# 16-bit halves of f turned by DMA transposes instead of TensorE, and two more PSUM banks for y

**Trace summary.** One profiled execution on the slowest core, in us unless ns is written; L12 is line 12 of the kernel. 1 busy time (PEld: TensorE's weight loads), 2 busy tenths in 40 slices (PEclk: granted clock), 3 DMA queues, 4 the chain that ended last, 5 costly groups with the idle time before them and its releaser, 6 DMA issues.

```text
span 1966.6 us, 58923 instructions
## 1 busy us (share of the span) xinstructions
PE 1906.7 (97%) x21198; PEld 1704.2 (87%) x21198; DVE 1549.0 (79%) x2425; ACT 1262.0 (64%) x2179; POOL 1067.2 (54%) x1261
## 2 busy tenths in 40 slices
PE   1999999999999999999999999999999999999997
PEld 1888888888888888888888888988888988888986
DVE  6878778877788878887878878888788887888754
ACT  1666666666666666666666666666666666666663
POOL 4555555555555455555555555555555555555551
PEclk9999999999999999999999999999999999999999
DMA  7366666666666666666666666666666666666633
GB/s 247 109 212 212 220 219 209 221 210 223 219 209 211 220 224 216 212 209 222 224 214 212 211 222 224 211 213 211 224 213 218 215 213 224 211 212 219 216 113 132
DMA packets 237424, 411.68 MB, mean 209 GB/s; under 512 B 7648, under 2 KB 237280, under 8 KB 237408
## 3 DMA queue, kind: packets, MB, share of 16 engines
q1 hardware_dynamic: 237408, 411.47, 62.0%
HBM read 205.92 MB, written 205.52 MB: 209 GB/s over the span
## 4 chain that ended last, share of the span: by engine, by line
PE 96%; DVE 2%; issue 1%; ACT 1%; ACTq 0%; SPq 0%; POOL 0%; DMA 0%; DVEq 0%; POOLq 0%
PE f_bank L765 10%; PE y_banks L765 10%; PE y_banks L766 9%; PE ft_banks L814 9%; PE y_banks L767 9%; PE f_bank L766 9%; PE f_bank L767 9%; PE even_bank L829 6%; PE even_bank L830 6%; PE even_bank L831 6%; PE odd_bank L831 3%; PE odd_bank L829 3%; PE odd_bank L830 3%; DVE stats L571 1%; PE small_bank L783 1%
## 5 line engine op out<-in xcount | busy, mean ns | idle before, releaser
L347 POOL TENSOR_TENSOR x_lo<-x_ring,x_hi 128x448 fp32r<-128x448 f32 x896 | 936.3, 1065 | 764.2 <-ACT x_hi L467 759.8
L698 DVE SCALAR_TENSOR_TENSOR x_ring<-y_banks,bfuse,x_ring 128x896 f32 (+3 forms) x512 | 522.2, 1030 | 227.7 <-PE y_banks L767 227.7
L571 DVE BATCH_NORM_STATS2 stats<-x_ring 128x6 f32 (+1 forms) x896 | 512.8, 613 | 2.1 <-DMA x_ring<-in_x_dram 2.1
L467 ACT ACTIVATE x_hi<-x_ring 128x448 fp32r (+1 forms) x896 | 462.8, 566 | 0.0
L829 PE MATMUL even_bank<-band_hi,ft_hi 128*128 128x96 f16 (+3 forms) x3136 | 407.5, 203 | 0.0
L830 PE MATMUL even_bank<-band_lo,ft_hi 128*128 128x96 f16 (+3 forms) x3136 | 405.4, 202 | 0.0
L831 PE MATMUL even_bank<-band_hi_down,ft_lo 128*128 128x96 f16 (+3 forms) x3136 | 403.5, 201 | 0.0
L829 PEld LDWEIGHTS even_bank<-band_hi,ft_hi 128*128 128x128 f16 x3136 | 296.8, 98 | 91.3 <-issue 91.3
L689 DVE SCALAR_TENSOR_TENSOR ft_lo<-ft_hi,ft_banks 128x896 f16<-128x896 f16 x224 | 241.7, 1079 | 169.2 <-ACT ft_hi L484 169.2
L765 PE MATMUL f_bank<-x_hi,wn_hi 128*128 128x448 f32 (+1 forms) x896 | 351.4, 392 | 5.4 <-POOL wn_lo L382 5.4
L765 PE MATMUL y_banks<-o_hi,wfuse_hi 128*128 128x448 f32 x898 | 350.0, 390 | 5.8 <-DVE o_lo L682 2.9
(11 more groups left out here) (109 smaller groups left out, 2978.9 us busy)
## 6 DMA issues: line engine op xcount, KB each, us to landing
x_ring<-in_x_dram SPq DMA_DIRECT2D x224, 896.0 KB, 6.2
out_dram<-x_ring SPq DMA_DIRECT2D x224, 896.0 KB, 4.5
wconv_raw<-in_L_conv_W_conv_dram SPq DMA_DIRECT2D x1, 256.0 KB
wfuse_raw<-in_L_conv_W_fuse_dram SPq DMA_DIRECT2D x1, 128.0 KB
bfuse<-in_L_conv_b_fuse_dram SPq DMA_DIRECT2D x2, 0.5 KB
taps_row<-in_L_conv_wck_dram SPq DMA_DIRECT2D x2, 0.0 KB
taps_row<-in_L_conv_bck_dram SPq DMA_DIRECT2D x2, 0.0 KB
bconv<-in_L_conv_b_conv_dram SPq DMA_DIRECT2D x1, 0.5 KB
```

The costliest lines, as they stand in the source:

```text
L347: pool.tensor_tensor(x_lo[:, s, t, 0:CHUNK], x_ring[:, t, bass.ds(at, CHUNK)], x_hi[:, s, t, 0:CHUNK].bitcast(F32), ALU.subtract).then_inc ...
L467: nc.scalar.activation(x_hi[:, small_slot(j), t, 0:CHUNK], x_ring[:, t, bass.ds(at, CHUNK)], ACT.Copy).then_inc(xh_ready, 1)
L571: ins = nc.vector.bn_stats(stats[:, t, bass.ds(BN * k, BN)], x_ring[:, t, bass.ds(at, CHUNK)])
L698: ins = nc.vector.scalar_tensor_tensor(xs, y_pair[:, :, lo:hi], bfuse[:, h:h + 1], xs, ALU.add, ALU.add)
```

**Old kernel.**

| | before |
|---|---|
| time, median of 3 runs | 1967.09 us |
| time of the profiled execution | 1968.43 us |
| its span in the trace | 1966.6 us |
| TensorE busy (matmul) | 1906.7 us, 97% |
| VectorE busy | 1549.0 us, 79% |
| ScalarE busy | 1262.0 us, 64% |
| GpSimd busy | 1067.2 us, 54% |
| DMA engines busy, 16 engines' span | 62.0%, mean 209 GB/s |
| granted TensorE clock | 0.998 |

**Reference program.**

```python
def _L0_conv_ref(x, W_conv, b_conv, wk, bk, wck, bck, wk2, bk2, wck2, bck2, W_fuse, b_fuse):
    f = relu(einsum('nchw,oc->nohw', x, W_conv) + b_conv[None, :, None, None])
    g = relu(x.mean((2, 3)) @ W_conv.T + b_conv)
    kern1 = ((g[:, :, None] * wk + bk) * wck + bck).reshape(N, CM, K1, K1)
    kern2 = ((g[:, :, None] * wk2 + bk2) * wck2 + bck2).reshape(N, CM, K2, K2)
    o1 = _dw_conv(f, kern1, dil=1, pad=(K1 - 1) // 2)
    o2 = _dw_conv(f, kern2, dil=2, pad=2)
    y1 = einsum('nchw,oc->nohw', o1, W_fuse) + b_fuse[None, :, None, None]
    y2 = einsum('nchw,oc->nohw', o2, W_fuse) + b_fuse[None, :, None, None]
    return concatenate([y1, y2], axis=1)

x = x + _L0_conv_ref(_gn(x), ...)      # N, C, H, W = 32, 512, 56, 56; CM = 128; K1, K2 = 5, 3
```

**Patch.** f and g\*f are no longer turned on TensorE. ScalarE rounds `f_pair` to a 16-bit half with channels still on the partitions (`fp_hi`), GpSimd takes the rest (`fp_lo`), and SyncE issues two DMA transposes per step, one for each half, 224 KB each, that write `ft_hi` and `ft_lo` in SBUF. VectorE's `rest_of_ft` goes away. The PSUM banks of the transposes go to y, which now has a pair of banks for each half, so `fuse` waits for the addition of two halves earlier, not of one. SyncE issues the transposes of group g+2 ahead of the store of group g-1 and the load that follows it. ScalarE now rounds all four parts of x before it makes f. The factor 2^11 between the halves goes away with `band_hi_down`.

```diff
-        y_banks = banks("y_banks", 2)
-        ft_banks = banks("ft_banks", 2)
+        y_banks = banks("y_banks", 4)
...
+            def transpose(g, j, first=False):
+                sl = small_slot(j)
+                for source, ready, to, done in ((fp_hi, fh_ready, ft_hi, th_done), (fp_lo, fl_ready, ft_lo, tl_done)):
+                    sp.wait_ge(ready, g + 1)
+                    sp.sem_inc(sp_paced, 1)
+                    if not first:
+                        sp.wait_ge(windows_read, g - 1)
+                        sp.sem_inc(sp_paced, 1)
+                    sp.dma_start_transpose(to[:, sl, :].rearrange("p (q c) -> p q c", c=CM),
+                                           source[:, :]).then_inc(done, 16)
...
+            def step(n, j, plain):
+                g = group_no(n, j)
+                if plain or g + CONV_LEAD < CHUNKS:
+                    transpose(g + CONV_LEAD, j + CONV_LEAD)
+                if plain or g > 0:
+                    loads = plain or g - 1 < CHUNKS - AHEAD
+                    store(g - 1, loads, plain or g > 1)
+                    if loads:
+                        load_ahead(g - 1)
...
+            def rest_of_f(g):
+                pool.wait_ge(fh_ready, g + 1)
+                if not isinstance(g, int) or g > 0:
+                    pool.wait_ge(tl_done, 16 * g)
+                pool.tensor_tensor(fp_lo[:, :], f_all, fp_hi[:, :], ALU.subtract).then_inc(fl_ready, 1)
...
             def make_f(g):
                 act.wait_ge(f_done, g + 1)
+                if not isinstance(g, int) or g > 0:
+                    act.wait_ge(fl_ready, g)
...
-            def round_ft(g, j):
-                act.wait_ge(t_done, g + 1)
-                nc.scalar.activation(ft_hi[:, small_slot(j), :], ft_all, ACT.Copy,
-                                     scale=1.0 / SPLIT).then_inc(fth_ready, 1)
+            def round_f(g):
+                act.wait_ge(gf_ready, g + 1)
+                if not isinstance(g, int) or g > 0:
+                    act.wait_ge(th_done, 16 * g)
+                nc.scalar.activation(fp_hi[:, :], f_all, ACT.Copy).then_inc(fh_ready, 1)
...
-                if norms or j + CONV_LEAD < GROUPS:
-                    rest_of_ft(g + CONV_LEAD, j + CONV_LEAD)
                 add_y(g, 1, at, before)
...
-                    ins = nc.tensor.matmul(dst, fl, bh_down, start=False, stop=q == TILES - 1, skip_group_check=True)
+                    ins = nc.tensor.matmul(dst, fl, bh, start=False, stop=q == TILES - 1, skip_group_check=True)
...
-                pe.wait_ge(y_added, Y_START + y_no(g, h) - 1)
+                pe.wait_ge(y_added, Y_START + y_no(g, h) - 2)
...
-                pe.wait_ge(ftl_ready, g + 1)
+                pe.wait_ge(th_done, 16 * (g + 1))
+                pe.wait_ge(tl_done, 16 * (g + 1))
                 bands(even_v, -HALO, j).then_inc(even_done, 1)
...
                 ins = bands(even_v, 2 * BAND_ROWS - HALO, j, fresh=True)
+                ins.then_inc(windows_read, 1)
...
-                if more:
-                    transposes(lead)
                 fuse(g, 1)
```

More of the change, by code:

```diff
@@ L41 @@
 STATS_LEAD = 10
-Y_START = 1
+Y_START = 2
 BN = 6
@@ L49 @@
 SEAM = HALO * W
-SPLIT = 2.0 ** 11
 TOP = 2.0 ** 14
@@ L92, in build @@
         f_pair = sb("f_pair", [P, TILES, 2, TILE])
+        fp_hi = sb("fp_hi", [P, TILES * 2 * TILE], F16)
+        fp_lo = sb("fp_lo", [P, TILES * 2 * TILE], F16)
         ft_hi = sb("ft_hi", [P, 3, TILES * CM], F16)
@@ L99, in build @@
         band_lo = sb("band_lo", [P, 2, WIN], F16)
-        band_hi_down = sb("band_hi_down", [P, 2, WIN], F16)
         band_f32 = sb("band_f32", [P, 2, WIN])
@@ L169, in band_columns @@
             return b[:, 0:2 * BAND].rearrange("p (k n) -> p k n", k=2)
-        y_pair = y_banks[:, :].rearrange("p (k n) -> p k n", k=2)
-        ft_all = ft_banks[:, 0:TILES * CM]
+        y_halves = y_banks[:, :].rearrange("p (h k n) -> p h k n", h=2, k=2)
+        f_all = f_pair[:, :, :, :].rearrange("p q a m -> p (q a m)")
         first_loaded = [sem(f"first_loaded{k}") for k in range(GROUPS)]
@@ L217, in build @@
         gf_ready = sem("gf_ready")
-        t_done = sem("t_done")
-        fth_ready = sem("fth_ready")
-        ftl_ready = sem("ftl_ready")
+        fh_ready = sem("fh_ready")
+        fl_ready = sem("fl_ready")
+        th_done = sem("th_done")
+        tl_done = sem("tl_done")
+        windows_read = sem("windows_read")
+        sp_paced = sem("sp_paced")
         odd_done = sem("odd_done")
@@ L286, in _, with store @@
             sp.sem_inc(y_stored, START)
-            def store(k, earlier=True):
-                n, j = k // GROUPS, k % GROUPS
+            def transpose(g, j, first=False):
[8 more added lines that the diff above has]
+                                           source[:, :]).then_inc(done, 16)
+            def store(k, loads=True, earlier=True):
                 sp.wait_ge(y_added, Y_START + y_no(k + 1, 1))
+                sp.sem_inc(sp_paced, 1)
                 if earlier:
                     sp.wait_ge(y_stored, 16 * k + START)
+                    sp.sem_inc(sp_paced, 1)
                     sp.wait_ge(x_loaded, 16 * k + START if loads else START + 16 * (CHUNKS - AHEAD))
-                sp.dma_start(out_chunks[n, :, :, bass.ds(j * CHUNK, CHUNK)],
+                    sp.sem_inc(sp_paced, 1)
+                sp.dma_start(out_chunks[k // GROUPS, :, :, bass.ds(k % GROUPS * CHUNK, CHUNK)],
                              x_ring[:, :, bass.ds((k % RING) * CHUNK, CHUNK)]).then_inc(y_stored, 16)
@@ L303, in load_ahead, with image @@
                              x_chunks[m // GROUPS, :, :, bass.ds(m % GROUPS * CHUNK, CHUNK)]).then_inc(x_loaded, 16)
[L305 to L313, removed]
+            def step(n, j, plain):
[7 more added lines that the diff above has]
+                        load_ahead(g - 1)
+            def image(n, plain):
+                for j in range(GROUPS):
+                    step(n, j, plain)
+            for j in range(CONV_LEAD):
+                transpose(j, j, first=True)
+            image(0, False)
+            with sp.Fori(1, N - 2) as n:
+                image(n, True)
+            image(N - 2, False)
+            image(N - 1, False)
+            store(CHUNKS - 1, loads=False)
             sp.wait_ge(y_stored, START + 16 * CHUNKS)
@@ L386, in image @@
                 here, there = pool.snap(slot(n)), pool.snap(slot(n + 1))
-                for j in range(GROUPS - ROUND_LEAD if final else GROUPS):
+                for j in range(GROUPS):
                     g, k, at = group_no(n, j + ROUND_LEAD), j + ROUND_LEAD, ahead(j, ROUND_LEAD, here, there)
-                    if j == NORM_FROM:
+                    if final and k >= GROUPS:
+                        pass
+                    elif j == NORM_FROM:
                         split_shift(n + 1)
@@ L397, in image @@
                         split_x(g, k, at)
+                    if not final or j + CONV_LEAD < GROUPS:
+                        rest_of_f(group_no(n, j + CONV_LEAD))
             split_x(0, 0, 0)
@@ L435, in _ @@
             rest_of_weights(0)
+            rest_of_f(0)
             split_x(2, 2, 2 * CHUNK)
+            rest_of_f(1)
             with pool.Fori(0, N - 1) as n:
@@ L505, in step @@
                     round_x(j + ROUND_LEAD, at, (0, 1))
-                if j == NORM_FROM and not final:
-                    root(n + 1)
+                    if j == NORM_FROM and not final:
+                        root(n + 1)
+                    round_x(j + ROUND_LEAD, at, (2, 3))
                 if convs:
@@ L512, in step @@
                     make_gf(lead)
[L513 to L518, removed]
+                    if j == NORM_FROM and not final:
+                        round_weights(n + 1)
+                    round_f(lead)
             def image(n, final):
@@ L536, in _ @@
             make_gf(0)
-            round_ft(0, 0)
+            round_f(0)
             act.wait_ge(first_loaded[2], 16)
@@ L541, in _ @@
             make_gf(1)
-            round_ft(1, 1)
+            round_f(1)
             with act.Fori(0, N - 1) as n:
@@ L609, in _ @@
             link(nc.vector.reciprocal(bound[:, 0:2], bound[:, 2:4]))
-            link(nc.vector.tensor_scalar(f_scale[:, :], bound[:, 0:1], TOP * SPLIT, None, ALU.mult))
+            link(nc.vector.tensor_scalar(f_scale[:, :], bound[:, 0:1], TOP, None, ALU.mult))
             nc.vector.tensor_tensor(bconv_scaled[:, :], bconv[:, :], f_scale[:, :], ALU.mult)
@@ L675, in _ @@
             link(nc.vector.tensor_copy(band_hi[:, :, :], band_f32[:, :, :]))
-            nc.vector.tensor_scalar(band_hi_down[:, :, :], band_hi[:, :, :], 1.0 / SPLIT, None, ALU.mult)
             nc.vector.tensor_tensor(band_lo[:, :, :], band_f32[:, :, :], band_hi[:, :, :],
@@ L684, in rest_of_band @@
                                                ALU.mult, ALU.subtract).then_inc(ol_ready, 1)
[L686 to L690, removed]
             def add_y(g, h, at, before=None):
```

(26 more changed lines are left out.)

**Forecast.** TensorE was taken to bound the kernel before and most likely after: 1967 minus 217 is 1750, and some 15 us for a longer start and waits behind the crowded queue give 1765 us, range 1740 to 2120.

**Effect.** Change in run time: +2.1%.

The changed kernel takes 2009.9 us (median of four runs; 2005.69 to 2011.58) beside 1967.56 us before (four runs), a ratio of 1.021 (1.0195 to 1.0226): slower, where 1765 us was forecast.

What follows compares the result with a forecast made beforehand.

Steps and rivals of the forecast that it cites:

- The ring lets loads run far ahead: DMA queue: loads and stores, one of each in flight, get slower, but the ring lets them run far ahead.
- The halves themselves reached the filter in time: Way from f over ScalarE, GpSimd and the DMA queue: more than one step of lead before the filter reads it.
- The price of a transpose: DMA queue: 0.46 MB more per step at plain-copy price, 1.36 us, so 6.8 of 7.5 us busy.
- The prediction's way to a slower kernel: DMA queue: transposes cost three times a plain copy, 4.1 us; 9.5 us a step, about 2170 us; slower at 0.37.
- the break-even: DMA queue: transposes at 3.1 us a step, 2.3 times the plain price, would equal today's time.
- What comes off TensorE: TensorE: seven transposes per step leave its path, 0.97 us a step, 217 us in 224 steps; a step lasts 7.52 us.
- GpSimd's new work: GpSimd: a subtraction of twice the 1065 ns width, about 2.1 us more; busy 6.4 of 7.5 us, which still fits.

**Why the prediction was wrong.**

The main cause of the slower kernel is SyncE's one program order, together with halves of f that come late once an image. The store and the load of x now stand behind two transposes that wait for the 16-bit halves of f. In the step that makes the next image's weights, ScalarE and GpSimd deliver the halves some 5 us late: the low half ended at 1011.1 us and next at 1024.1, 13 us apart, where 7.6 to 8.5 us lie between the ends before. The DMA engines are two thirds empty meanwhile (share 0.35 over 5 us), and the load lands late. VectorE stops for it (4.49 us in the image shown) ahead of work that TensorE needs, and TensorE stops for 3.34 us and soon runs for some 3 us at its lower clock.

With the halves moved ahead of the weights in that one step, and nothing else changed, the kernel took 1921.2 us instead of 2009.9 and was 2.4% faster than the kernel before: these 89 us turned a gain of 46 us into a loss of 42. Between the two traces TensorE's wait for that work of VectorE fell from 123.7 to 50.9 us and its busy time, with the clock, from 1805.1 to 1760.9, while its wait for the new weights rose from 5.4 to 31.9. That the order makes the loads late is seen where it was turned round: with the store and the load ahead of the transposes VectorE's waits for loads, 259.0 us, were gone, but the halves came late and the kernel took 2379.2 us. No run issued the transposes from another engine's queue.

- **"The ring lets loads run far ahead" was the step that failed.** The prediction let loads and stores get slower at no cost, since the ring holds 14 groups. The lead that counts is that from the issue of a load to its first reader. VectorE takes the statistics of a group ten groups ahead, and the load issued behind the transposes of step g is needed in step g+2. Late halves use that lead up. The halves themselves reached the filter in time, as forecast, but for one wait of 4.6 us; the load that stands behind them in SyncE's program did not. How short the lead is was to be seen in the trace before: VectorE asks for the load issued at 1003.57 ahead of the `o_lo` (the low half of the filtered group) at 1010.59, 7.0 us later, and a load took 6.2 us to land (median), so some 0.8 us were to spare.

```profile
1003.57 0.39 SPq L302 DMA_DIRECT2D x_ring<-in_x_dram  x1
...
1010.59 0.68 DVE L682 SCALAR_TENSOR_TENSOR o_lo<-odd_bank,o_scale,o_hi 128x448 fp32r<-128x448 f32 x1
```

- **The price of a transpose was mis-sized.** 1.36 us a step was set, the price of a plain copy. Taken as the DMA packet time (share times span) above that of the kernel before, over 224 steps, plain copies in the same place cost 1.39 us a step ((0.776 x 1971.3 - 0.620 x 1966.6) / 224), the transposes 2.76 us ((0.914 x 2009.8 - 0.620 x 1966.6) / 224), twice as much; what crowding adds to the packets of loads and stores is counted in. So the queue needs 8.2 us a step where TensorE needs 7.5, and 224 x 8.2 with some 55 us of start and end is 1890 us: this bound alone would have put the forecast 125 us higher, still faster than before. It shows where the halves came early in the weights' step and SyncE waited for the previous load only behind the store: 1900.0 us with the DMA engines 98% busy, and 1858.7 us with plain copies in place of the transposes.
- **The prediction's way to a slower kernel was another one.** There the transposes cost three times the plain price and the queue becomes the bound, with the break-even at 2.3 times. The price was 2.0 times, below it, and the kernel was slower all the same, by late loads. Plain copies in place of the transposes (f is then not turned), which take that price away, gained only 31 us (1978.9 us), since the late load stayed. That 2009.9 us lies within the stated range of 1740 to 2120 us is no credit to either account.
- **What comes off TensorE was close, a little too large.** 0.97 us a step was read from the transposes to the next matmul. Ordinary steps went from 8.35 us (VectorE's `o_lo` at 1018.45, 1026.78, 1035.16 before) to 7.6 us where no load holds them (its additions at 1045.01 and 1052.62 after), about 0.75 us. Other ordinary steps of the changed kernel wait for their load and take 8.0 to 8.5 us (the next additions stand at 1060.76 and 1068.74, two earlier ones at 991.60 and 1000.08).
- **GpSimd's new work was sized right and its place was not looked at.** 2.1 us more a step was forecast, 1.90 us measured, and GpSimd is 73% busy. In the weights' step, though, the new subtraction comes behind the weights and four parts of x.
- **What stays open.** From 2009.9 us the early halves took off 89 us, SyncE's wait for the previous load put behind the store 21, and plain copies in place of the transposes 41; that kernel still took 1858.7 us, with TensorE 62% of the chain. The 94 us left to 1765 match the two steps of each image around the weights, 9.3 and 8.8 us where the others take 7.6 (2.9 us in 32 images are 94 us). TensorE waits some 27 us there for the new weights (32.0 in all, 5.4 of them once at the start); what the rest is was not tried, nor was VectorE's wait for the load put behind `o_lo`, which does not need it.

**What to carry to other kernels.**

When work moves from a compute engine to a DMA queue, ask what stands behind it in the issuing engine's program: a transfer that waits for an engine holds back every later transfer of that program, however empty the DMA engines are (here a share of 0.35). Count the lead of a load from its issue to its first reader, in the worst step of the period and not the mean one. Price a DMA by its pieces, and add up the packet time of a step beside the new bound of the engine that was freed.

**What the runs showed of the hardware.**

- The DMA transposes, 224 KB of 16-bit values each, brought 415,744 packets more than before for 102.8 MB, 247 bytes each, at 24 ns of one engine's time ((1837 - 1219) us x 16 / 415,744); the packets of the kernel before carry 1733 bytes in 82 ns, those that plain copies of the same bytes brought 1593 bytes in 77 ns. Two transposes a step are 0.459 MB in 2.76 us, 166 GB/s of packet time.
- The Trainium skill, in Advanced Engine Details and Errata, section X-Bar Transpose (TRN2), says that transposing DMAs are as fast as regular ones. Here, from SBUF to SBUF beside loads and stores, they took twice the packet time of plain copies of the same bytes, and the measurement decides.
- The issue of a transpose holds SyncE for 1.22 us at least, that of a plain copy of the same 224 KB for 0.47 us.
- With plain copies in place of the transposes TensorE stood for 2.8 us, and from 1010 to 1015 us its granted clock was 0.50, the lower of its two levels (1.2 GHz): the float32 matmuls followed each other every 0.37 us, where they do at 0.20 us at the full clock. With the transposes and the halves moved ahead of the weights, TensorE's longest wait for `o_lo` was 1.5 us and not 4.9, and the mean clock 0.996 and not 0.963.
